# C matrices of a state-space scan read as finished diagonal images from HBM, with normalisation and residual sum on VectorE and dense operations placed in half steps

## What was changed

- `high`, `rest`, `middle`, `low`, the 16 `pick` products of an item and their 16 maskings are gone. ACT copies the dbc result to `rows` once (`rows{q}`), DVE writes the 32 rows of B and C to `spread` in the order (position in strip, strip) and frees the bank (`perm{q}`).
- SP stores the C part of `spread` in `c_rows` in HBM, in 512 pieces of 16 values, each at the start of a row of 528 values of which the other 512 have been set to zero at the start. Read with a pitch of 512 instead of 528, row t is the image in which the values of position t of all 16 strips stand in columns 16t to 16t+15 and all else is zero: the diagonal form. `load_pick` brings it as 128 pieces of 2 KB for each k, at steps 2, 5, 9 and 13 of each quarter. `pick` is now (position in strip, strip), so the 32 columns of a weight load are 64 B apart. It has one copy in place of two.
- The normalisation moves from POOL to DVE, with 1/sqrt kept in the PSUM bank of the variance by ACT. The product y*z is written in place in `psD` and the residual sum moves from POOL to DVE in two halves (`new{c}{h}`).
- ACT and DVE have a second place for dense operations, between the two halves of a step (`others(0)`), written as .5 in `DO`. Both tables have new numbers; `USES` goes from 50 products to 34.

```diff
-      "back00": 137, "back01": 138, "pick00": 48, "pick01": 50, "pick02": 55, "pick03": 57, "pick10": 68,
...
+      "dt21": 80, "conv30": 85, "conv31": 87, "dbc3": 93, "dt30": 96, "dt31": 99, "back10": 121, "back11": 122,
...
+      "exp_dt0": 53.0, "log_dt0": 54.5, "add_dt0": 58, "u0": 58, "rows0": 47, "perm0": 47.5, "conv10": 55.0,
...
             def store_rows(j, par, q):
-                sp.wait_ge(hi_done, SEGS * j + q + 1)
+                sp.wait_ge(rows_set, SEGS * j + q + 1)
                 sp.dma_start(b_rows[par, q], rows[0:N, :]).then_inc(rows_stored, 16)
+                wait_freed(sp, j, par, f"dbc{q}")
+                sp.dma_start(c_rows[q].rearrange("(n t d) -> n t d", n=N, t=STRIP)[:, :, 0:BLKS],
+                             spread[N:2 * N, :, :]).then_inc(rows_stored, 16)
+
+            def load_pick(i, q, k):
+
+                wait(sp, weighed, pairs_before(*before(i, q), k, 3) + 1)
+                row = STRIP * DILATE
+                shifted = c_rows[q, 4 * k * row:4 * k * row + row * 4].rearrange("(n t) -> n t", n=4)[:, 0:STRIP * T]
+                sp.dma_start(pick[:, k, :, :].rearrange("p t b -> p (t b)"),
+                             shifted.rearrange("n (t d) -> t n d", t=STRIP)).then_inc(pick_loaded[k], 16)
...
                     load_row(i, b % 2, s)
+                    for k in range(GROUPS):
+                        if s % N == PICK_LEAD[k]:
+                            load_pick(i, s // N, k)
...
                 if w == 0:
-                    wait_freed(pe, i, par, f"pick{q}{k}")
+                    wait(pe, pick_loaded[k], 16 * (SEGS * i + q + 1))
...
-                    mm = pe.matmul(psY[b * STRIP:(b + 1) * STRIP, w, :], pick[:, q % 2, k, 4 * w + b, :],
+                    mm = pe.matmul(psY[b * STRIP:(b + 1) * STRIP, w, :], pick[:, k, :, 4 * w + b],
...
                 exp_dA(par, q, m, 0, g)
                 copy_turned(*now, 0)
+                others(0)
                 exp_dA(par, q, m, 1, g)
                 copy_turned(*now, 1)
...
-                        nc.scalar.activation(bc_hi[:, :], psD[bank][0:96, :], ACT.Copy)
-                        wait(act, rows_stored, 16 * (SEGS * j + q))
-                        nc.scalar.activation(rows[:, :], psD[bank][:, :], ACT.Copy).then_inc(hi_done, 1)
-                    if t == DO[f"middle{q}"]:
-                        wait(act, rest_done, SEGS * j + q + 1)
-                        nc.scalar.activation(bc_hi[:, :], psD[bank][0:96, :], ACT.Copy).then_inc(mid_done, 1)
+                        wait(act, rows_stored, 32 * (SEGS * j + q))
+                        nc.scalar.activation(rows[:, :], psD[bank][:, :], ACT.Copy).then_inc(rows_set, 1)
...
-                nc.gpsimd.tensor_tensor(x_res[:, :, :], x_res[:, :, :], yz[:, :, :],
-                                        ALU.add).then_inc(x_new, 1)
...
+                    if t == DO[f"norm{c}"]:
+                        bank = bank_of(j, par, f"var{c}")
+                        wait(dve, rstd_done, 2 * j + c + 1)
+                        wait(dve, sq_done, 2 * j + c + 1)
+                        dve.tensor_tensor(xc[:, :, :], xc[:, :, :],
+                                          psD[bank][:, :].unsqueeze(1).broadcast_to([P, H2, T]),
+                                          ALU.mult).then_inc(psd_free[bank], 1)
...
+                        if t == DO[f"new{c}{h}"]:
+                            wait(dve, yz_done, 4 * j + 2 * (1 - c) + h + 1)
+                            wait(dve, res_loaded, 16 * (2 * j + 2 - c))
+                            dve.tensor_tensor(x_res[:, h, :], psD[bank][:, :], x_res[:, h, :],
+                                              ALU.add).then_inc(psd_free[bank], 1)
...
+                    if t == DO[f"perm{q}"]:
+                        wait(dve, rows_set, SEGS * j + q + 1)
+                        wait(dve, rows_stored, 32 * (SEGS * j + q))
+                        dve.tensor_scalar(spread[:, :, :].rearrange("n t b -> n b t"),
+                                          psD[bank][0:2 * N, :].rearrange("n (b t) -> n b t", t=STRIP),
+                                          1.0, None, ALU.mult).then_inc(psd_free[bank], 1)
```

More of the change, by code:

```diff
@@ L78 @@
 RANK = {name: k for k, name in enumerate(USES)}
-LATE = max(list(AT.values()) + list(DO.values())) - 2 * STEPS + 1
+LATE = int(max(list(AT.values()) + list(DO.values()))) - 2 * STEPS + 2
 def uses_in(window, before=None):
@@ L172, in scan_layers @@
         hT = sb("hT", [P, SLOTS, 2, 2, C])
-        pick = sb("pick", [P, 2, GROUPS, BLKS, STRIP])
+        pick = sb("pick", [P, GROUPS, STRIP, BLKS])
         state = sb("state", [P, GROUPS, H2, 4])
@@ L189, in scan_layers @@
         res_loaded = sem("res_loaded")
-        mask_set = sem("mask_set")
+        zeros_set = sem("zeros_set")
+        zeros_stored = sem("zeros_stored")
+        pick_loaded = [sem(f"pick_loaded{k}") for k in range(GROUPS)]
         x_stored = sem("x_stored")
@@ L249, in run @@
             for t in range(STEPS):
-                dense(0, 0, t)
+                for part in range(2):
+                    dense(0, 0, t, part)
             def pair(i0, last=False):
@@ L270, in run @@
                 tail(s)
-                dense(ITEMS - 1, 1, 2 * STEPS + s)
+                for part in range(2):
+                    dense(ITEMS - 1, 1, 2 * STEPS + s, part)
         def loads(j, par, each):
@@ L415, in _ @@
             load_xc(0, 0, 0)
+            sp.wait_ge(zeros_set, 1)
+            flat = hE[:, 0, :, :, :].rearrange("p h t n -> p (h t n)")
+            for q in range(SEGS):
+                size = N * STRIP * DILATE // P
+                sp.dma_start(c_rows[q].rearrange("(r x) -> r x", r=P), flat[:, 0:size]).then_inc(zeros_stored, 16)
             load_xc(0, 0, 1)
+            sp.wait_ge(zeros_stored, 16 * SEGS)
             for q in range(SEGS):
@@ L506, in step, with dense @@
                         add_d(i, par, q, half)
-            def dense(j, par, t, part=None):
+            def dense(j, par, t, part):
                 for name in USES:
@@ L520, in dense @@
                         wait(pe, psd_free[bank], nth_in_bank(j, name))
-                    mms = range(H2) if part is None or whole else range(part, part + 1)
+                    mms = range(H2) if whole else range(part, part + 1)
                     if kind == "bias":
@@ L539, in dense @@
                         wait(pe, gw_done, j + 1)
[L540 removed]
+                        if bank_of(j, par, f"var{c}") != bank:
+                            wait_freed(pe, j, par, f"var{c}")
                         for h in mms:
@@ L562, in dense @@
                         q, e = int(name[-2]), int(name[-1])
-                        wait(pe, hi_done, SEGS * j + q + 1)
+                        wait(pe, rows_set, SEGS * j + q + 1)
                         mm = pe.matmul(out, w[par][96:P, W_DT + e * P:W_DT + (e + 1) * P],
                                        rows[96:P, :], start=True, stop=True)
-                    elif kind == "pick":
-                        q, k = int(name[-2]), int(name[-1])
-                        if bank_of(j, par, f"dbc{q}") != bank:
-                            wait_freed(pe, j, par, f"dbc{q}")
-                        mm = pe.matmul(out, sel[:, k, :, :].rearrange("p t n -> p (t n)"), bc[:, q, :],
-                                       start=True, stop=True)
                     else:
@@ L673, in read_softplus, with dense @@
                 nc.scalar.activation(size, psD[bank][:, :], ACT.Abs, bias=bias).then_inc(psd_free[bank], 1)
-            def dense(j, par, t):
+            def dense(j, par, step, part):
+                t = step if part else step - 0.5
                 if t == DO["neg0"]:
@@ L767, in _ @@
             act.wait_ge(const_loaded, 16)
-            for k in range(GROUPS):
-                at = P + 2 + N + 4 * k
-                nc.scalar.activation(sel[:, k, :, :], const[0:96, at:at + 4].unsqueeze(1).broadcast_to([96, STRIP, 4]),
-                                     ACT.Copy).then_inc(sel_set, 1)
             def tail(s):
@@ L796, in step, with dense @@
                                         ALU.mult).then_inc(du_done, 1)
-                others()
-            def add_new(i, par, c):
-                wait(pool, res_loaded, 16 * (2 * i + 2 - c))
-                wait_freed(pool, i, par, f"back{c}0", f"back{c}1")
-                nc.gpsimd.tensor_tensor(x_res[:, :, :], x_res[:, :, :], yz[:, :, :],
-                                        ALU.add).then_inc(x_new, 1)
-            def dense(j, par, t):
-                for c in range(2):
-                    if t == DO[f"new{c}"]:
-                        add_new(j, par, c)
-                    if t == DO[f"norm{c}"]:
-                        wait(pool, rstd_done, 2 * j + c + 1)
-                        wait(pool, sq_done, 2 * j + c + 1)
-                        nc.gpsimd.tensor_tensor(xc[:, :, :], xc[:, :, :],
```

(21 more changed lines are left out.)

94 lines of the change are left out of this document (28 added, 66 removed), and 31 rows, old and new, of tables (AT, DO).

## The program it belongs to

```python
def _ssm(x, dbc_w, dtp_w, dtp_b, A_log, Dp):          # D_STATE 16, DT_RANK 32
    dbc = einsum('bld,ed->ble', x, dbc_w)
    delta, Bm, Cm = split(dbc, [32, 48], axis=-1)
    delta = softplus(einsum('blr,dr->bld', delta, dtp_w) + dtp_b)
    # h = exp(delta*A) * h + delta*B*x ;  y = sum over the 16 states of h * C
    ...
    return y + x * Dp
def _block(x, p):
    xn = layernorm(x) * ln_g + ln_b
    xp = xn @ pw + pb;  z = silu(xp)
    xf = softplus(xp @ cfw + cfb);           x1 = _ssm(xf, ...)
    xb = softplus(reversed(xp) @ cbw + cbb); x2 = reversed(_ssm(xb, ...))
    return x1 * z + x2 * z + skip
```

## The kernel as it stood

| | |
|---|---|
| median of 3 runs | 20277.72 us (20269.74 to 20278.24) |
| the profiled execution | 20276.06 us, its span 20274.3 us |
| busy: ACT, POOL, DVE, PE | 90%, 88%, 88%, 86% |
| the scan part, 101 to 20030 us | 19929 us, 3.24 us a step |
| granted TensorE clock, mean | 0.918 |
| DMA, share of 16 engines | 32% |

### Its profile

How to read it: one execution, slowest core, us unless ns; L and a number is a source line. 1 busy time by engine, 2 the same in 40 slices (tenths; PEclk the granted TensorE clock), 3 DMA queues, 4 the chain that set the end, 5 groups by cost and what they waited for, 6 DMA issues and landing times. The chain is left out here.

```text
span 20274.3 us, 410818 instructions
## 1 busy us (share of the span) xinstructions
PE 17468.8 (86%) x118569; PEld 9555.2 (47%) x118569; DVE 17753.5 (88%) x17703; ACT 18149.2 (90%) x31445; POOL 17931.8 (88%) x7684
## 2 busy tenths in 40 slices
PE   7888888888888888888888888888888888888886
PEld 4444444444444444444444444444444444444443
DVE  7888888888888888888888888888888888888897
ACT  8999989999999989999899989999899999999895
POOL 7988988999889888989889898889889998898894
PEclk9999999999999999999899999999999999999998
DMA  3333333333333333333333333333333333333332
GB/s 109 104 103 104 104 101 104 104 102 103 102 103 104 103 102 103 102 103 103 104 103 103 105 103 100 103 105 104 102 104 104 102 103 103 103 104 103 102 103 92
DMA packets 1078147, 2087.21 MB, mean 103 GB/s; under 512 B 118160, under 2 KB 118560, under 8 KB 1062688
## 3 DMA queue, kind: packets, MB, share of 16 engines
q1 hardware_dynamic: 1075616, 2057.47, 31.7%
HBM read 1935.32 MB, written 130.08 MB: 102 GB/s over the span
## 5 line engine op out<-in xcount | busy, mean ns | idle before, releaser
L794 POOL TENSOR_TENSOR du<-u,bB 128x1024 f32<-128x1024 f32 x6144 | 14408.2, 2382 | 1028.0 <-DVE hE L861 1028.0
L436 PE MATMUL psT<-const,hE 128*128 128x128 f32 x49152 | 8063.1, 299 | 1848.9 <-ACT hT L609 1287.6
L651 ACT ACTIVATE psA<-delta,negA 128x512 f32<-128x512 f32 x12288 | 8739.2, 711 | 960.9 <-DVE hE L861 855.8
L436 PEld LDWEIGHTS psT<-const,hE 128*128 128x128 f32 x49152 | 5823.8, 150 | 6386.1 <-ACT hT L609 3366.6
L861 DVE TENSOR_TENSOR_SCAN hE<-psA,du 128x512 f32<-128x512 f32 x6144 | 7180.8, 1210 | 1474.7 <-ACT psA L651 762.5
L861 DVE TENSOR_TENSOR_SCAN hE<-psA,state,du 128x512 f32<-128x512 f32 x6144 | 7580.2, 1272 | 652.2 <-ACT psA L651 498.2
L609 ACT ACTIVATE hT<-psT 128x512 f32<-128x512 f32 x9984 | 6072.1, 608 | 503.0 <-PE psT L436 493.9
L464 PE MATMUL psY<-hT,pick 128*32 128x256 f32 x49152 | 4205.7, 416 | 110.1 <-issue 106.8
L464 PEld LDWEIGHTS psY<-hT,pick 128*32 128x32 f32 x49152 | 993.6, 111 | 2554.8 <-issue 1641.5
L823 POOL TENSOR_TENSOR delta<-delta,a_dt 128x1024 f32<-128x1024 f32 x384 | 909.2, 2368 | 937.1 <-ACT a_dt L743 934.6
L552 PE MATMUL psD<-xp,w 128*128 128x512 f32 x3072 | 1716.1, 643 | 3.5 <-ACT a_conv L673 1.8
(11 more groups left out here) (122 smaller groups left out, 13697.5 us busy)
## 6 DMA issues: line engine op xcount, KB each, us to landing
bB<-b_rows SPq DMA_DIRECT2D x6144, 256.0 KB, 3.2
w<-w_in SPq DMA_DIRECT2D x96, 1047.0 KB, 4.9
xc<-x_layers SPq DMA_DIRECT2D x192, 512.0 KB, 4.8
x_res<-x_layers SPq DMA_DIRECT2D x192, 512.0 KB, 4.8
x_layers<-x_res SPq DMA_DIRECT2D x192, 512.0 KB, 4.4
b_rows<-rows SPq DMA_DIRECT2D x384, 32.0 KB, 3.0
x_layers<-x_in SPq DMA_DIRECT2D x16, 512.0 KB, 15.4
image<-x_layers SPq DMA_DIRECT2D x8, 1024.0 KB, 14.2
```

Source lines behind the costliest of these rows:

```text
L436: return pe.matmul(out, data, ident, start=start, stop=stop, is_transpose=True, skip_group_check=True)
L651: nc.scalar.activation(psA[:, h, :], delta[:, q % 2, h, :], ACT.Exp, scale=negA[par][:, h, n:n + 1]).then_inc(dA_ready, 1)
L794: nc.gpsimd.tensor_tensor(du[:, s % 4, :, :], u[:, q % 2, :, :], bB[:, ring, :].unsqueeze(1).broadcast_to([P, H2, T]), ALU.mult).then_inc( ...
```

## Expected

The prediction took ACT's work plus its waits for DVE and PE as the bound. From 20276 it took 449 for shed work and 559 for waits, added 20 for zeroing: 19288, forecast as 19290 us, range 18800 to 19870.

## Timing with the edit

Change in run time: -2.8%.

The changed kernel takes 19704.35 us (median of 4 runs, 19698.17 to 19717.4), the kernel before 20276.32; the ratio is 0.9719, 95% interval 0.9702 to 0.9736. It is 572 us faster where 986 had been forecast: inside the range, the right way, and a good half of the size.

What follows compares the result with a forecast made beforehand.

Steps and rivals of the forecast that it cites:

- What ACT sheds counts in full, -449: ACT: dropping the two rounded copies takes 449 us off the time, as ACT is busiest and has no slack.
- A third of ACT's 1677 us of waits goes, -559: ACT's waits for DVE and PE: a third taken off, 559 us; ends nothing (19850) and two thirds (18730).
- The worst stretch is the start of an item inside the loop: Item start: in 27 us DVE busy 15.1, PE's clock 0.68, DVE waiting 7.36 us for PE's turned states.
- rival 1: Only ACT's work counts; waits set by scan recurrence and PE's turning, ACT's idle time stays: 19850 us, chance 0.22.
- DVE's net, -839: DVE: loses maskings and subtractions, 1581.7 us, gets normalisations, residual sums and `spread` writes, 743; net 839 us less.
- PE, -625 and its 465 us of waits: PE loses 625.4 us of `pick` products and the 465.2 us it stood idle before them.
- POOL's work is nearly free, 39 us: POOL runs ahead; taking work from it alone buys the 39 us DVE waits for `du`, and little more.
- 20 us for the zeroing: Start of kernel: zeroing `c_rows`, four transfers of 1.08 MB at about 4.9 us each, charged 20 us.
- DMA at most 43%, hidden: DMA queue: 393216 more packets add 11.6 points to 31.7%; 43% taken as upper end, and hidden.
- Weight loads 39 ns dearer, hidden: `pick` weight loads, columns 64 B apart: 39 ns more for each of 49152, 1917 us in all, expected hidden.
- Rival 3: PE becomes the bound through its dearer weight loads, in `weigh`: slower, 21200 us, chance 0.07.
- Rival 4: Gain lost in SP's queue: `pick` loads wait for `weighed`, B rows come late; about 20280 us, chance 0.05.

Runs made afterwards that it cites:

- images-alone kernel: Kernel before with only the making of `pick` changed (C images from HBM), old whole-step tables, normalisation and residual sum on POOL: ratio 0.9685 to the kernel before.
- the fastest kernel: C images from HBM, normalisation and residual sum on POOL, old tables except the changed kernel's numbers for steps 16 to 43: 19378 us.

## Review

### Why the prediction was right in its range and short in its size

- *What ACT sheds counts in full, -449.* Its busy time fell by 426. Put back into the images-alone kernel, the two copies cost 284 us, so there "in full" was too much by a third.
- *A third of ACT's 1677 us of waits goes, -559.* This is the term that failed. The four waits fell by 276 us, 149 came back at the projection and the returns of the loop, and ACT's idle time fell by 126 in the scan part. The step that failed is the argument from a total: DVE's dense work is 41% less, so the waits for DVE go down with it. The runs show that they don't. In the images-alone kernel DVE is busy 1042 us less than before, none of the large pieces is there, and the four waits still sum to 1413. What the normalisation and the residual sum add shows at single places: 2.7 us without a scan at step 12 in the old tables, and 1.19 + 1.00 us in one half step at step 48, a stretch that lost 4.9 us. That ACT waits for the piece that lies between two scans is the reading that fits these places; that it explains all of the 433 us that lack isn't shown.
- *The worst stretch is the start of an item inside the loop.* That was right: 9.3 of 11.6 us a pair are in the items that begin with a return. The forecast used it only against rival 1 and gave it no term.
- *DVE's net, -839.* Measured -560. Of the 279 us that lack, 134 are the write of `spread`, 1016 ns in place of 667 (the upper bound was 1196); y*z in place adds 13 (683 ns in place of 670), and the rest no run gives.
- *Normalisation 1196 and residual sum 670 ns.* 1193 and 671.
- *PE, -625 and its 465 us of waits.* Busy -303; the C products alone took 130 us more (4336 for 4206). The waits at the `pick` products went, but PE now stands 228 us before the dt products, where it stood 128, and 164 of them are for the residual sum to free a bank, since a bank is held for two DVE operations.
- *POOL's work is nearly free, 39 us.* 87 us for putting 914 back, with DVE relieved of 486. If that work is nearly free on POOL, little is to be had by moving it to DVE; the forecast priced both halves and didn't draw that conclusion. In the old tables the moves cost 2.4 points, in the new ones they gained 0.4. POOL is idle 2283 us in the scan part where about 2000 had been expected: it was freed of 820 us and the time fell by 572.
- *20 us for the zeroing.* Not seen: each transfer landed in 9.5 us and not 4.9, but the scan part begins at 94 us where it began at 101.
- *DMA at most 43%, hidden.* 39.8%. A store of 512 pieces lands in 3.1 us, as worked out, a `pick` load in 3.8, where 3.2 had been taken from a row load. Nobody waits for `pick`.
- *Weight loads 39 ns dearer, hidden.* 40 ns, hidden. Rival 3 had its mechanism and its price, and no effect.
- *Rival 1, 19850,* was nearer than the forecast: ACT's idle time did stay, at 1721 us of 1847. Its reason, that recurrence and turning set the waits, isn't shown in full: in the images-alone kernel ACT's wait for turned states fell from 494 to 157 us, that for scans rose from 856 to 1046, and its idle time over the whole span fell by 209.
- *Rival 4:* SP waited for PE at the `pick` loads 171 us in all, and POOL for rows of B 3.4 us.

What stays open: in the kernel with the normalisation a step earlier, steps 48 to 55 at a granted clock of 1.00 take 2.4 us more than in the kernel before, and a fall of the clock goes with another 1.6 to 3.8. Whether PE's stalls bring the clock down or the lower clock the stalls, and why the items with a return give back what the others gain, no run shows.

### What to carry to other kernels

When engines meet every step through a buffer of one step, the sum of an engine's work is a poor price for what is added to it or taken from it; look also at the longest piece that it makes between two meetings. Read a loop's items by kind: the one behind the loop's return can hold most of a gain, and one item's window can mislead. Work on an engine that runs ahead is cheap, and moving it to even out the busy shares can cost: 2.4 points here in one table, for two moves that gained 0.4 in another. A table of places belongs to the work for which it was made; compare stretch by stretch, and take each from the kernel that is faster there.

### What the runs showed of the hardware

- A weight load of 32 float32 columns 64 B apart took 150 ns, side by side 110. A VectorE copy from PSUM of 32 x 512 with 64 B between the written values took 1016 ns, side by side 664.
- 512 pieces of 64 B stored to HBM landed in 3.1 us, as the store of 16 rows of 2 KB beside them (3.1).
- The C products behind those loads took 426 ns with the columns 64 B apart and 411 ns side by side.
- PE's granted clock was 1.00 in the 10 us that hold the pile and 0.55 in the 7.5 us behind them, and 1.00 throughout the same steps in the fastest kernel. In one kernel the same 8 steps took 26.3 us at 1.00, 27.9 at 0.94 and 30.1 at 0.83.
